# Splitting the last attention pair by query half, with the first half normalised first

## The chip, the cores and the metric

One Trainium2 chip, all 8 cores. Each core computes one sequence of 512 tokens on its own; no data passes between cores. The metric is the device time of the slowest core in microseconds.

## The reference

A pre-norm attention block with 16 heads, then a pre-norm mixture of experts. Cut to what matters:

```
x   = x + attention(layernorm(x))             # (8, 512, 128), 16 heads of 64
y   = layernorm(x)
logits = y @ gate_w.T                          # 8 experts
idx = top_k(logits + beta, 2)
c   = sigmoid(logits) at idx, 0 elsewhere
out = x + shared_expert(y) + sum_e c[e] * down_e(silu(y @ gate_e) * (y @ up_e))
```

All 8 routed experts are computed for all tokens and weighted with c; with the shared expert these are nine, each with 256 hidden channels.

## The kernel before

Values are kept as a high and a low part, and a product is three matmuls (`split3`: high by high, high by low, low by high; L186 to L188). The 512 tokens of a core are 4 tiles of 128; a *half* is 2 tiles, 256 tokens. The program is written by hand for each engine, with semaphores: what an engine does next is the order of the calls in its block, and nothing reorders it.

**Attention** runs over 8 pairs of heads (u = 0 to 7; LAST = 7). A pair has four *pieces* of scores, numbered 0 to 3, in two alternating PSUM buffers (scores0, scores1). For each piece TensorE writes the scores (`pe_scores`, L420 and L421), ScalarE takes the exponential twice (L698 in f32, L699 in f16), and GpSimd or VectorE subtracts to get the low part (`p_low`, L712). Then TensorE forms the weighted sums of V (`pe_pv`, 24 matmuls for 2 tiles of queries), VectorE divides by the row sum (`dve_norm`, L770 and L773), TensorE transposes. In the last pair a piece is one head and one query half. `piece(i)` gives (head, half) as (i // 2, i % 2): head 0 first, both halves, then head 1. The score matmuls need, per head, a row of negated maxima that SyncE brings by DMA (`put_m`, m_row).

**The tail of the attention** (`pe_tail`, `dve_tail`) fits the output projections of earlier pairs (`pe_y`) between the last pair's weighted sums. Then, per half j: `pe_tail_ot` transposes the last pair's output (L613), ScalarE adds a bias (`act_oc`, L725, tile raw), yT (residual and earlier projections, made by `dve_ya`, L783) is transposed into PSUM (L647), and `pe_tail_x2` adds the last projection there in f32 (L622). This is the new x by tokens.

**The second normalisation** works on it in groups 2 and 3 (first and second half): `ln_stats` (L202) and `ln_aggr` (L207) on VectorE, `ln_rstd` (L213, L215) on ScalarE, `ln_norm` (L220) on VectorE, `ln_transpose` (L226) on TensorE, then the high part (L231 on ScalarE for group 2, L235 on VectorE for group 3) and the low part (L239). `keep_warm` (L341) is a run of transposes of the identity that nobody reads.

**Logits, routing, experts.** `logits(pe, j)` computes half j's logits with six small products. When both halves are there ScalarE takes a tanh (L1275), and VectorE runs the routing chain: L1161 to L1183, small steps on eleven lines, with the first expert's product (L1157) among them; the last step, L1183, raises the semaphore s_rw. TensorE waits for s_rw in expert 1 before it transposes the routing weights (L933, after that expert's second gate product); GpSimd waits for s_rw before its first subtraction (L982). Each expert has a gate and an up product for each of 2 blocks of 128 hidden channels, then the down product (L954 to L956). L898 broadcasts an expert's weights. SiLU is L1282 on ScalarE.

Of the kernel before, what the change touches and what calls it, by code (L numbers as in the profile page):

```python
# [18 lines left out]
P = 128  # L19
L = 512  # L20
D = 128
HD = 64
NPAIR = 8
# [16 lines left out]
def build_program():  # L40
# [15 lines left out]
    with ctx:  # L56
# [266 lines left out]

        LOW_VECTOR = [4 * LAST - 1, 4 * LAST, 4 * LAST + 3]
# [84 lines left out]
        def pe_scores(pe, u, i):  # L409
            h, half = piece(i)  # L410
# [173 lines left out]
        def pe_tail_pv(pe, h, j):  # L584

            n = 2 * h + j
# [21 lines left out]
        def pe_tail_ot(pe, j):  # L608
            pe.wait_ge(s_on, 2 * LAST + 3 + j)
# [6 lines left out]
        def pe_tail_x2(pe, j):  # L616

            pe.wait_ge(s_oc, j + 1)
# [6 lines left out]
        def pe_tail(pe):  # L625
# [12 lines left out]
            pe_tail_pv(pe, 0, 1)  # L638
            pe_y(pe, 2)
            pe_tail_pv(pe, 1, 0)  # L640
            pe_y(pe, 3)
            pe_y(pe, LAST - 1)
            pe_tail_pv_last(pe)
            pe_tail_ot(pe, 0)
            for t in range(KT):
                pe.wait_ge(s_ya, t // HT + 1)
                pe.matmul(x2_bank[t // HT][:, (t % HT) * D:(t % HT + 1) * D], yT[:, t * P:(t + 1) * P], ident[:, :],  # L647
                          is_transpose=True, start=(t % HT == 0), stop=False)
            pe_tail_ot(pe, 1)
# [31 lines left out]
        def prob_at(u, i, part):  # L681

            h, half = piece(i)
# [7 lines left out]
        def act_exp(act, u, i):  # L691

            n, h = 4 * u + i, piece(i)[0]
# [85 lines left out]
        def dve_ya(dve):  # L779
            dve.wait_ge(s_y, LAST - KEPT)  # L780
            dve.wait_ge(s_xt, 16)
            for j in range(2):
                dve.scalar_tensor_tensor(out=yT[:, HALF[j]], in0=x_bank[:, HALF[j]], scalar=bias[:, 3 * NPAIR:],  # L783
                                         in1=yT[:, HALF[j]], op0=ALU.add, op1=ALU.add).then_inc(s_ya, 1)
# [52 lines left out]
        def dve_tail_norm(dve, h, j):  # L837
            dve_norm(dve, LAST, h, tail_o_bank[2 * h + j][:, 0:HT * (HD + 1)], slice(j * HT, (j + 1) * HT), 2 * LAST + 2 * h + j)

        def dve_tail(dve):  # L840
# [10 lines left out]
            for j in range(2):  # L851
                dve.wait_ge(s_x2, j + 1)
# [516 lines left out]
```

## Time and profile before

| | |
|---|---|
| median of 3 runs | 166.49 us (166.44 to 167.71) |
| profiled execution | 166.54 us |
| its span, slowest core (core 4) | 164.8 us |
| spans of all cores | 164.1 to 164.8 us |
| granted TensorE clock, mean of a core | 0.997 to 1.000 |
| TensorE busy | 157.6 us, 96% of the span |
| VectorE, ScalarE, GpSimd busy | 119.3, 119.3, 117.6 us |

The span runs from a core's first to its last instruction. All times within the trace are counted from the span's start, on core 4 unless another core is named. Busy matmuls overlap, so the start of the next matmul tells more than the length of one. A row's bracket is the engine's idle time before it, and who ended it.

### The profile page before, as it was taken

How to read it: one execution, taken by the hardware profiler on the slowest of the kernel's cores; microseconds unless marked ns; L12 is line 12 of the kernel's file. 1: busy time of each engine (PE TensorE's matmuls, PEld its weight loads, DVE VectorE, ACT ScalarE, POOL GpSimd, SP SyncE). 2: the span in 40 equal slices, each digit the busy share in tenths (PEclk: the TensorE clock that was granted, in tenths of full speed). 3: DMA queues.
4: the chain of work that ended last, by engine and by line, in shares of the span. 5: the costliest groups of instructions: out<-in, count | busy, mean ns of one | idle time of the engine just before them, and what ended most of it. 6: DMA issues, size and time to landing. Idle time of an engine off the chain costs nothing.

```text
span 164.8 us, 3695 instructions; the slowest of 8 cores (164.1 to 164.8 us)
## 1 busy us (share of the span) xinstructions
PE 157.6 (96%) x1414; PEld 121.1 (74%) x1414; DVE 119.3 (72%) x207; ACT 119.3 (72%) x167; POOL 117.6 (71%) x83
## 2 busy tenths in 40 slices
PE   6989999999999999999999999999999999999992
PEld 6856678668568668668667668978697868888872
DVE  6656965876966976976867866447856999898683
ACT  3576987799988889979978986881647457575550
POOL 5139995996989999997997579691406466757661
PEclk9999999999999999999999999999999999999999
DMA  6396696591793784892893894600000000000001
GB/s 82 79 261 220 132 230 120 115 229 42 186 213 87 190 209 90 204 218 62 217 220 71 222 225 112 187 0 0 6 0 2 0 0 4 0 0 0 0 0 64
DMA packets 7489, 17.72 MB, mean 108 GB/s; under 512 B 1272, under 2 KB 2096, under 8 KB 7472
## 3 DMA queue, kind: packets, MB, share of 16 engines
q1 hardware_dynamic: 7472, 17.49, 45.1%
q8 instruction: 11, 0.18, 0.4%
q14 instruction: 6, 0.05, 0.1%
HBM read 6.18 MB, written 0.26 MB: 39 GB/s over the span
## 4 chain that ended last, share of the span: by engine, by line
PE 79%; DVE 9%; ACT 4%; DMA 3%; issue 2%; POOL 2%; DVEq 0%; ACTq 0%
PE scores L420 9%; PE scores L421 7%; PE scores L188 5%; PE scores L186 5%; PE scores L187 5%; PE ox_bank L432 4%; PE ox_bank L433 4%; PE ox_bank L434 4%; PE ox_bank L186 4%; PE ox_bank L376 3%; PE qk_bank L376 3%; PE ox_bank L188 2%; PE ox_bank L187 2%; DVE mx L751 2%; PE ox_bank L954 2%
## 5 line engine op out<-in xcount | busy, mean ns | idle before, releaser
L712 POOL TENSOR_TENSOR prob<-e,prob 128x1024 f16<-128x1024 f32 x29 | 62.2, 2152 | 12.2 <-ACT prob L699 11.8
L698 ACT ACTIVATE e<-scores 128x1024 f32<-128x1024 f32 x31 | 31.8, 1027 | 8.2 <-PE scores L421 5.7
L982 POOL TENSOR_TENSOR qk<-prob,qk 128x512 fp32r<-128x512 f32 x16 | 21.9, 1375 | 17.7 <-ACT qk L976 9.9
L699 ACT ACTIVATE prob<-scores 128x1024 f16<-128x1024 f32 x31 | 31.9, 1028 | 0.0
L420 PE MATMUL scores<-qk 128*128 128x512 f32 (+1 forms) x64 | 25.4, 405 | 0.3 <-DMA qk<-m_row 0.3
L432 PE MATMUL ox_bank<-v_hl,prob 128*128 128x65 f16 x224 | 22.9, 193 | 0.2 <-DVE mx L751 0.2
L421 PE MATMUL scores<-qk 65*128 65x512 f32 (+1 forms) x64 | 23.0, 369 | 0.0
L433 PE MATMUL ox_bank<-v_hl,prob 128*128 128x64 f16 x224 | 22.8, 195 | 0.0
L434 PE MATMUL ox_bank<-v_hl,prob 128*128 128x65 f16 x224 | 22.7, 192 | 0.0
L432 PEld LDWEIGHTS ox_bank<-v_hl,prob 128*128 128x128 f16 x224 | 20.5, 96 | 2.9 <-DVE mx L751 1.8
L751 DVE TENSOR_REDUCE mx<-qk_bank 128x2 f32<-128x1024 f32 x15 | 18.3, 1222 | 3.6 <-PE qk_bank L376 3.6
L433 PEld LDWEIGHTS ox_bank<-v_hl,prob 128*128 128x128 f16 x224 | 20.7, 97 | 0.1
L434 PEld LDWEIGHTS ox_bank<-v_hl,prob 128*128 128x128 f16 x224 | 20.8, 99 | 0.0
L751 DVE TENSOR_REDUCE mx<-ox_bank 128x2 f32<-128x1024 f32 x13 | 15.9, 1226 | 4.8 <-PE ox_bank L376 4.3
L420 PEld LDWEIGHTS scores<-qk 128*128 128x128 f32 x64 | 12.1, 189 | 7.2 <-issue 5.9
L976 ACT ACTIVATE qk<-prob 128x512 fp32r<-128x512 f32 x16 | 10.1, 631 | 8.8 <-DVE prob L1157 8.8
L186 PE MATMUL scores<-xT,w_exp 128*128 128x512 f32 (+1 forms) x37 | 14.4, 391 | 0.0
L1282 ACT ACTIVATE e<-scores 128x512 f32<-128x512 f32 x18 | 10.6, 595 | 5.1 <-PE scores L188 5.0
L188 PE MATMUL scores<-xT,w_exp 128*128 128x512 f32 (+1 forms) x37 | 14.2, 383 | 0.0
L187 PE MATMUL scores<-xT,w_exp 128*128 128x512 f32 (+1 forms) x37 | 14.2, 383 | 0.0
L1151 DVE TENSOR_TENSOR e<-qk_bank,e 128x512 f32<-128x512 f32 x16 | 11.0, 687 | 3.1 <-ACT e L1282 2.1
L421 PEld LDWEIGHTS scores<-qk 65*128 65x128 f32 x64 | 12.2, 190 | 1.2
(226 smaller groups left out, 384.5 us busy)
## 6 DMA issues: line engine op xcount, KB each, us to landing
qk<-nat SPq DMA_DIRECT2D x14, 384.0 KB, 3.9
qk<-nat SPq DMA_DIRECT2D x42, 128.0 KB, 3.8
raw<-experts SPq DMA_DIRECT2D x9, 384.0 KB, 3.8
raw<-wv SPq DMA_DIRECT2D x1, 512.0 KB, 5.1
raw<-wqk SPq DMA_DIRECT2D x1, 512.0 KB, 7.7
raw<-wo SPq DMA_DIRECT2D x1, 512.0 KB, 8.7
xn<-x SPq DMA_DIRECT2D x2, 128.0 KB, 2.4
raw<-wqk SPq DMA_DIRECT2D x1, 256.0 KB, 6.9
```

The costliest lines, as they stand in the source:

```text
L186: pe.matmul(out_ap, sta_hi, mov_hi, start=start, stop=False)
L187: pe.matmul(out_ap, sta_hi, mov_lo, start=False, stop=False)
L188: return pe.matmul(out_ap, sta_lo, mov_hi, start=False, stop=stop)
L420: pe.matmul(dst, k1[:, u % 2, h, ts], q1[:, u % 2, h, qs], start=True, stop=False)
L421: last = pe.matmul(dst, k2[0:R, u % 2, h, ts], q2[0:R, u % 2, h, qs], start=False, stop=True)
L432: pe.matmul(dst, hi, v[:, 0:HD + 1], start=(t == 0), stop=False)
L433: pe.matmul(dst[:, 0:HD], hi, v[:, HD + 1:], start=False, stop=False)
L434: last = pe.matmul(dst, lo, v[:, 0:HD + 1], start=False, stop=(t == KT - 1))
L698: act.activation(e32[:, i % 2, :], s_bank[i % 2][:, :], ACT.Exp, scale=SCALE)
L699: act.activation(prob_at(u, i, 0), by_tile(u, s_bank[i % 2][:, :]), ACT.Exp, scale=SCALE).then_inc(s_exp, 1)
L712: eng.tensor_tensor(prob_at(u, i, 1), by_tile(u, e32[:, i % 2, :]), prob_at(u, i, 0), ALU.subtract).then_inc(lows, 1)
L751: dve.reduce_max(out, max_pair(u, j)[:, :].rearrange("p (b k) -> p b k", b=2), AX.X).then_inc(s_mx, 1)
```

## The change

In the last pair the pieces are numbered by query half (`piece_of`): head 0 and head 1 of the first half, then of the second. The weighted sums, the divisions and the transposes follow that order. The first half's transposes of the output move ahead of two earlier projections, and its residual comes before the second half's transposes. VectorE and ScalarE finish group 2's normalisation before they take up group 3's scaling. TensorE's program loses both `keep_warm` runs of the tail; the first half's logits and the first-half columns of the first expert's four products stand around group 3's transposes, and the second half's logits and columns come after them.

```diff
+        def piece_of(u, i):
+
+            return piece(i) if u < LAST else (i % 2, i // 2)
...
         def pe_tail_pv(pe, h, j):
 
-            n = 2 * h + j
+            n = 2 * j + h
...
         def pe_tail_ot(pe, j):
-            pe.wait_ge(s_on, 2 * LAST + 3 + j)
+            pe.wait_ge(s_on, 2 * LAST + 2 + 2 * j)
...
         def pe_tail_x2(pe, j):
 
+            pe.wait_ge(s_ya, j + 1)
+            for t in range(j * HT, (j + 1) * HT):
+                pe.matmul(x2_bank[j][:, (t % HT) * D:(t % HT + 1) * D], yT[:, t * P:(t + 1) * P], ident[:, :],
+                          is_transpose=True, start=(t % HT == 0), stop=False)
...
             pe_y(pe, 1)
-            pe_tail_pv(pe, 0, 1)
+            pe_tail_pv(pe, 1, 0)
             pe_y(pe, 2)
-            pe_tail_pv(pe, 1, 0)
+            pe_tail_ot(pe, 0)
             pe_y(pe, 3)
             pe_y(pe, LAST - 1)
+            pe_tail_pv(pe, 0, 1)
             pe_tail_pv_last(pe)
-            pe_tail_ot(pe, 0)
-            for t in range(KT):
-                pe.wait_ge(s_ya, t // HT + 1)
-                pe.matmul(x2_bank[t // HT][:, (t % HT) * D:(t % HT + 1) * D], yT[:, t * P:(t + 1) * P], ident[:, :],
-                          is_transpose=True, start=(t % HT == 0), stop=False)
+            pe_tail_x2(pe, 0)
             pe_tail_ot(pe, 1)
-            pe_tail_x2(pe, 0)
             pe_tail_x2(pe, 1)
+            ln_transpose(pe, 2)
             pe.wait_ge(s_osp, 1)
             pe.matmul(x_bank[:, :], wo[:, LAST, 0], oT[:, 0], start=True, stop=False)
             pe.matmul(x_bank[:, :], wo[:, LAST, 1], oT[:, 0], start=False, stop=False)
-            keep_warm(pe, quarter[2], 7)
-            ln_transpose(pe, 2)
+            pe.wait_ge(s_gs, 3)
+            pe.wait_ge(s_xl, 3)
+            logits(pe, 0)
+            wait_split(pe, 0)
+            up_gate(pe, 0, 0, HALF[0])
+            ln_transpose(pe, 3)
+            up_gate(pe, 0, 1, HALF[0])
+            up_value(pe, 0, 0, HALF[0])
+            up_value(pe, 0, 1, HALF[0])
             pe.wait_ge(s_osp, 2)
             pe.matmul(x_bank[:, :], wo[:, LAST, 0], oT[:, 1], start=False, stop=False)
-            ln_transpose(pe, 3)
-            keep_warm(pe, quarter[2], 3)
...
         def act_exp(act, u, i):
 
-            n, h = 4 * u + i, piece(i)[0]
+            n, h = 4 * u + i, piece_of(u, i)[0]
...
-            dve_tail_norm(dve, 0, 1)
-            p_low(dve, LAST, 3)
-            dve_tail_norm(dve, 1, 0)
-            dve_ya(dve)
+            dve_tail_norm(dve, 1, 0)
+            p_low(dve, LAST, 3)
+            dve_ya(dve, 0)
+            dve_ya(dve, 1)
+            dve_tail_norm(dve, 0, 1)
             dve_tail_norm(dve, 1, 1)
...
         def up_first(pe):
 
-            wait_split(pe, 0)
-            up_gate(pe, 0, 0, HALF[0])
             pe.wait_ge(s_xl, 4)
             logits(pe, 1).then_inc(s_lg, 1)
-            up_gate(pe, 0, 0, HALF[1]).then_inc(m_g, 1)
-            up_value(pe, 0, 0).then_inc(m_u, 1)
-            up_gate(pe, 0, 1).then_inc(m_g, 1)
-            up_value(pe, 0, 1).then_inc(m_u, 1)
+            for k in range(MT):
+                up_gate(pe, 0, k, HALF[1]).then_inc(m_g, 1)
+                up_value(pe, 0, k, HALF[1]).then_inc(m_u, 1)
...
-                for j in range(2):
-                    ln_rstd(act, 2 + j)
+                ln_rstd(act, 2)
                 xT_high(act, 2)
+                ln_rstd(act, 3)
```

TensorE's queue from the second half's residual products to the first half's logits. Names: raw is the last pair's output with its bias, oT and wo_s the last projection, ident,xn a transpose of the normalised x, ident alone a filler, gsp,xT the logits. Before:

```order
L622 MATMUL scores1<-raw 128x128 x2
L653 MATMUL ox_bank<-oT,wo_s 128x512
L654 MATMUL ox_bank<-oT,wo_s 128x512
L341 MATMUL scores1<-ident 128x128 x7
L226 MATMUL scores0<-ident,xn 128x128 x2
L658 MATMUL ox_bank<-oT,wo_s 128x512
L226 MATMUL ox_bank<-ident,xn 128x128 x2
L341 MATMUL scores1<-ident 128x128 x3
L186 MATMUL qk_bank<-gsp,xT 128x8
```

And after:

```order
L630 MATMUL scores1<-raw 128x128 x2
L226 MATMUL scores0<-ident,xn 128x128 x2
L658 MATMUL ox_bank<-oT,wo_s 128x512
L659 MATMUL ox_bank<-oT,wo_s 128x512
L186 MATMUL qk_bank<-gsp,xT 128x8
```

The fillers are gone; the second half's transposes and the third projection matmul have left this stretch for a later place.

TensorE's queue from the first expert's first half-width product on (xT,w_exp), up to the first row of the second half's logits. Before:

```order
L186 MATMUL scores0<-xT,w_exp 128x256
L187 MATMUL scores0<-xT,w_exp 128x256
L188 MATMUL scores0<-xT,w_exp 128x256
L186 MATMUL qk_bank<-gsp,xT 128x8
L187 MATMUL qk_bank<-gsp,xT 128x8
```

And after, of each product the first of its three matmuls:

```order
L186 MATMUL scores0<-xT,w_exp 128x256
...
L226 MATMUL ox_bank<-ident,xn 128x128 x2
L186 MATMUL scores0<-xT,w_exp 128x256
...
L186 MATMUL scores1<-xT,w_exp 128x256
...
L186 MATMUL scores1<-xT,w_exp 128x256
...
L670 MATMUL ox_bank<-oT,wo_s 128x512
L186 MATMUL qk_bank<-gsp,xT 128x8
```

Ahead of the second half's logits there now stand two transposes, three more half-width products and one projection matmul.

VectorE's queue in the second normalisation; qk_bank holds the first half of the new x, scores the second. Before:

```order
L202 BN_STATS stats<-scores 128x6 x2
L207 BN_AGGR mv<-stats 128x2 x2
L220 TENSOR_SCALAR xn<-qk_bank,mv,rstd 128x128 x2
L220 TENSOR_SCALAR xn<-scores,mv,rstd 128x128 x2
L239 TENSOR_TENSOR xT<-scores,xT 128x256
L235 CAST xT<-ox_bank 128x256
L239 TENSOR_TENSOR xT<-ox_bank,xT 128x256
```

And after:

```order
L220 TENSOR_SCALAR xn<-qk_bank,mv,rstd 128x128 x2
L202 BN_STATS stats<-scores 128x6 x2
L207 BN_AGGR mv<-stats 128x2 x2
L239 TENSOR_TENSOR xT<-scores,xT 128x256
L220 TENSOR_SCALAR xn<-scores,mv,rstd 128x128 x2
L235 CAST xT<-ox_bank 128x256
L239 TENSOR_TENSOR xT<-ox_bank,xT 128x256
```

The first half's scaling moved ahead of the second half's statistics, and its low part ahead of the second half's scaling.

## Rows read from the trace of the kernel before

**Rows 1.** Busy time by stretch: window, length, PE, PEld, DVE, ACT, POOL, clock, DMA.
```profile
125.60:160.00 34.40, 33.82 (x150) 27.20 (x149) 29.09 (x42) 21.13 (x37) 22.60 (x18) 1.00 0.00 1
```

**Rows 2.** Timeline of TensorE up to the logits: start, us, engine, instruction.
```profile
100.64 0.36 PE L420 MATMUL scores<-qk 128*128 128x256 f32 x1 [0.29 <-DMA qk<-m_row]
...
106.22 0.37 PE L420 MATMUL scores<-qk 128*128 128x256 f32 x1
...
113.27 0.20 PE L599 MATMUL scores<-v_hl,prob 128*128 128x65 f16 x1
...
114.80 0.44 PE L613 MATMUL qk_bank<-ident,xn 128*128 128x128 f32 x2
115.07 0.63 PE L622 MATMUL qk_bank<-raw 128*128 128x128 f32 x4
115.80 0.71 PE L622 MATMUL scores<-raw 128*128 128x128 f32 x4
...
117.05 0.93 PE L341 MATMUL scores<-ident 128*128 128x128 f32 x7
...
119.35 0.24 PE L186 MATMUL qk_bank<-gsp,xT 128*128 128x8 f32 x1
...
120.45 0.17 PE L186 MATMUL qk_bank<-gsp,xT 128*128 128x8 f32 x1
...
121.03 0.36 PE L186 MATMUL scores<-xT,w_exp 128*128 128x256 f32 x1
```

**Rows 3.** Timeline of TensorE in the experts.
```profile
123.53 0.39 PE L186 MATMUL scores<-xT,w_exp 128*128 128x512 f32 x1
...
125.57 0.60 PE L933 MATMUL ox_bank<-ident,wv_s 128*128 128x128 f32 x4
...
132.77 0.50 PE L954 MATMUL ox_bank<-qk,w_exp 128*128 128x512 f32 x1 [0.25 <-POOL qk L982]
```

**Rows 4.** Timeline of VectorE.
```profile
104.33 0.18 DVE L770 RECIPROCAL rec<-qk_bank 128x4 f32<-128x4 f32 x1 [2.40 <-PE qk_bank L434]
...
115.73 0.50 DVE L202 BATCH_NORM_STATS2 stats<-qk_bank 128x6 f32<-128x128 f32 x2 [0.99 <-PE qk_bank L622]
...
117.24 0.70 DVE L220 TENSOR_SCALAR xn<-qk_bank,mv,rstd 128x128 f32<-128x128 f32 x2
...
118.78 0.42 DVE L239 TENSOR_TENSOR xT<-scores,xT 128x256 fp32r<-128x256 f32 x1
...
121.51 0.19 DVE L1161 TENSOR_TENSOR route<-qk_bank,first_s 128x32 f32<-128x32 f32 x1 [1.52 <-ACT route L1275]
...
122.43 0.69 DVE L1157 TENSOR_TENSOR prob<-scores,e 128x512 f32<-128x512 f32 x1 [0.32 <-PE scores L188]
...
124.85 0.19 DVE L1183 TENSOR_TENSOR wv_s<-route,wv_s 128x32 fp32r<-128x32 f32 x1
```

**Rows 5.** Timeline of ScalarE.
```profile
103.71 1.03 ACT L698 ACTIVATE e<-scores 128x1024 f32<-128x1024 f32 x1
104.61 1.04 ACT L699 ACTIVATE prob<-scores 128x1024 f16<-128x1024 f32 x1
...
116.88 0.20 ACT L215 ACTIVATE rstd<-logvar 128x2 f32<-128x2 f32 x1
...
121.67 0.60 ACT L1282 ACTIVATE e<-scores 128x512 f32<-128x512 f32 x1 [0.27 <-PE scores L188]
```

**Rows 6.** Timeline of GpSimd.
```profile
105.73 4.61 POOL L712 TENSOR_TENSOR prob<-e,prob 128x1024 f16<-128x1024 f32 x2 [1.24 <-ACT prob L699]
...
125.12 2.55 POOL L982 TENSOR_TENSOR qk<-prob,qk 128x512 fp32r<-128x512 f32 x2 [7.34 <-DVE wv_s L1183]
```

**Rows 7.** Timeline of SyncE's queue: the last pair's two shift rows.
```profile
98.80 1.30 SPq L877 DMA_DIRECT2D qk<-m_row  x2
```

**Rows 8.** Busy time by stretch on core 7, after its last matmul.
```profile
162.00:163.00 1.00, 0.00 (x0) 0.00 (x0) 0.00 (x0) 0.00 (x0) 0.00 (x0) 1.00 0.48 170
163.00:164.00 1.00, 0.00 (x0) 0.00 (x0) 0.00 (x0) 0.00 (x0) 0.00 (x0) 0.64 0.27 92
```

More of the change, by code:

```diff
@@ L409, in pe_scores @@
         def pe_scores(pe, u, i):
-            h, half = piece(i)
+            h, half = piece_of(u, i)
             wait(pe, s_exp, 4 * u + i - 1)
@@ L681, in prob_at @@
         def prob_at(u, i, part):
-            h, half = piece(i)
+            h, half = piece_of(u, i)
             if u < LAST:
@@ L777, in dve_norm_head, with dve_ya @@
             dve_norm(dve, u, h, bank[:, 0:KT * (HD + 1)], slice(0, KT), 2 * u + h)
-        def dve_ya(dve):
+        def dve_ya(dve, j):
             dve.wait_ge(s_y, LAST - KEPT)
             dve.wait_ge(s_xt, 16)
-            for j in range(2):
-                dve.scalar_tensor_tensor(out=yT[:, HALF[j]], in0=x_bank[:, HALF[j]], scalar=bias[:, 3 * NPAIR:],
-                                         in1=yT[:, HALF[j]], op0=ALU.add, op1=ALU.add).then_inc(s_ya, 1)
+            dve.scalar_tensor_tensor(out=yT[:, HALF[j]], in0=x_bank[:, HALF[j]], scalar=bias[:, 3 * NPAIR:],
+                                     in1=yT[:, HALF[j]], op0=ALU.add, op1=ALU.add).then_inc(s_ya, 1)
         def dve_unit_first(dve):
@@ L837, in dve_tail_norm @@
         def dve_tail_norm(dve, h, j):
-            dve_norm(dve, LAST, h, tail_o_bank[2 * h + j][:, 0:HT * (HD + 1)], slice(j * HT, (j + 1) * HT), 2 * LAST + 2 * h + j)
+            dve_norm(dve, LAST, h, tail_o_bank[2 * j + h][:, 0:HT * (HD + 1)], slice(j * HT, (j + 1) * HT), 2 * LAST + 2 * j + h)
         def dve_tail(dve):
@@ L845, in dve_tail @@
             dve_ol(dve, LAST - 1)
+            dve_tail_norm(dve, 1, 0)
+            p_low(dve, LAST, 3)
+            dve_ya(dve, 0)
+            dve_ya(dve, 1)
             dve_tail_norm(dve, 0, 1)
-            p_low(dve, LAST, 3)
-            dve_tail_norm(dve, 1, 0)
-            dve_ya(dve)
             dve_tail_norm(dve, 1, 1)
-            for j in range(2):
-                dve.wait_ge(s_x2, j + 1)
-                ln_stats(dve, 2 + j)
-                ln_aggr(dve, 2 + j)
-            for j in range(2):
-                ln_norm(dve, 2 + j)
+            dve.wait_ge(s_x2, 1)
+            ln_stats(dve, 2)
+            ln_aggr(dve, 2)
+            ln_norm(dve, 2)
+            dve.wait_ge(s_x2, 2)
+            ln_stats(dve, 3)
+            ln_aggr(dve, 3)
             xT_low(dve, 2)
+            ln_norm(dve, 3)
             xT_high_vector(dve)
@@ L1269, in _ @@
                     act_oc(act, j)
-                for j in range(2):
-                    ln_rstd(act, 2 + j)
+                ln_rstd(act, 2)
                 xT_high(act, 2)
+                ln_rstd(act, 3)
                 act.preload_act_table_set("silu_and_others")
@@ L1316, in _ @@
                 pe_tail(pe)
-                pe.wait_ge(s_gs, 3)
-                pe.wait_ge(s_xl, 3)
-                logits(pe, 0)
                 up_first(pe)
```

## The prediction

> **What bounds the kernel now.** I read the stretch table first. From 125.6 to 160.0 us TensorE is busy for 33.82 of 34.40 us at granted clock 1.00 [rows 1]: whatever delays it at 125.6 reaches the end undiminished, unless one of its few waits there absorbs it. So the change is worth what it does to the moment at which TensorE leaves the head of the second part. There I read each engine's timeline. TensorE's own queue is nearly gapless from 106 to 125.6, but not all of it is work: seven filler transposes take 0.93 us at 117.05, three more follow before the logits at 119.35, and the residual products of the second half wait for ScalarE until 115.80 [rows 2]. These are what an overlap can win. The same rows show what it can lose. VectorE's routing chain starts at 121.51, after the logits' second half (120.45), and its last step ends at 124.85 + 0.19 = 125.04; TensorE's transposes of the routing weights, which wait for it, start at 125.57 [rows 2 to 4]. The routing has only 0.5 us of slack. Behind it there is none: GpSimd sits idle 7.34 us for the chain's last step and starts 0.1 us after it [rows 6], and the path from the transposed weights over VectorE, ScalarE and GpSimd comes back to TensorE at 132.77, where the profile names GpSimd for a 0.25 us wait [rows 3]. A later routing therefore delays everything.
>
> **The sum is made against the profiled execution**, 166.54 us outside with a span of 164.8 on its slowest core; the median of the three runs is 166.49, so 0.05 us is all that lies between them. A measurement here can tell a change of about 1% (1.7 us) from none.
>
> **Part 1, pieces by query half.** Piece 1 now belongs to head 1. Its exponential overwrites head 1's probabilities, so ScalarE now waits for the last weighted sums of the pair before, which VectorE gets at 104.33; ScalarE started this piece at 103.71 [rows 4, 5]. It starts 0.64 later; its second activation starts 0.90 after the first and lasts 1.04, so it ends at 106.3. Behind it on ScalarE stands piece 2's exponential, which started at about 106.2 anyway: nothing there. TensorE's fourth block of scores needs the same buffer and started at 106.22 [rows 2]: 0.13 us late. GpSimd's two subtractions (105.73, 2.3 each) [rows 6] move by 0.6, to 111.0; the first is then done at 108.7, where ScalarE's last exponential of the part wants it, so that costs 0.1 on ScalarE, covered by the products TensorE has until 113.3. Head 1's shift row is now needed at TensorE's second block of scores, 101.7, instead of the third. SyncE issues the two rows from 98.80 within 1.30 us [rows 7], and TensorE's wait for the first ended at 100.64, 1.84 after the start of its issue [rows 2]; the second, 0.65 behind, lands by about 101.3. TensorE's first block of eight score matmuls fills it till 101.7 even so. I cost it at 0; the bounds are 0 and, should it land with the expert loads behind it, 1 us.
>
> **Part 2, the first half's residual earlier.** Two transposes now stand ahead of the last piece, 0.27 us by the pair at 114.80; it starts at 113.27 + 0.13 + 0.27 = 113.67 [rows 2]. It holds TensorE 0.75 us, then come two transposes of yT (0.25) and the first half's four residual instructions; in the kernel before VectorE had these 0.66 after their start (115.07 to 115.73) [rows 2, 4]. So statistics of the first half start at 114.42 + 0.25 + 0.66 = 115.33 instead of 115.73. The bias step on ScalarE (needed 111.9) and the two yT additions on VectorE (done at 114.0) are covered. The second half gets later: its transposes followed 1.53 after the last piece's start and its residual products 1.00 after that, so these start at 116.20 instead of 115.80 and end at 116.9.
>
> **Part 3, normalising half by half.** The scale of the first half was ready at 116.88 + 0.20, 1.35 after its statistics began [rows 4, 5]; now 116.68. VectorE then scales at once, without the second half's statistics ahead: 116.75 to 117.45 (0.70) instead of 117.24 to 117.94. TensorE transposes by 117.9 (a pair lasts 0.44 by the row at 114.80, and the first of the two starts before the scaling's end), ScalarE copies in about 0.4, and the low part needs 0.42 as in the row at 118.78 [rows 2, 4]: 118.75, so the logits' first half starts at **118.87** instead of 119.35, 0.48 us earlier. VectorE's second-half statistics (0.8) fit before that low part. TensorE meanwhile has the two 512-column products only; the ten fillers are gone, but most of their time comes back as idle time. The next scaling, of the second half, runs from 118.9 to 119.6, so only the logits and the first product really lie beside it.
>
> **Part 4, what now stands ahead of the second half's logits.** In the kernel before, they started 1.10 after the first half's (119.35 to 120.45): six small products and one 256-column product of three. Now there stand in addition two transposes (0.27), three more 256-column products (0.44 for the first, 0.34 each for the other two, half of the 0.68 that (125.57 - 123.53)/3 gives) and one 512-column matmul (0.23): 1.62 us [rows 2, 3]. They start at 118.87 + 1.10 + 1.62 = **121.59**, 1.14 later than 120.45. VectorE's copy and low part of the second half take 0.4 each after the transposes at 120.2 and are done by 121.4: covered, narrowly.
>
> **Part 5, TensorE's work is the same, and the routing is late.** After these logits (0.58) the four half products take 0.46 + 3 x 0.34, and the second expert starts at 123.65 against 123.53. So 0.48 won at the head has become 0.12 lost: the moved transposes and the matmul, which stood beside fillers, are now in line, and the two kinds of products are the same columns. Without the routing TensorE would reach the weight transposes at 125.69. The routing starts 1.14 later; it contains the first product of VectorE, which now waits for SiLU instead of TensorE. SiLU started at 121.67, 0.2 after the gate product of 121.03 was through [rows 2, 5]; now 121.59 + 0.58 + 0.46 + 0.18 = 122.8, and with its 0.60 the product starts at 123.46 against 122.43 [rows 4]. That is 1.03 later, and the rest of the chain has no wait in it: its last step ends at 126.07. TensorE starts the transposes at 126.13 instead of **125.57: 0.56 us later**. Covers for this I find none: GpSimd starts 1.03 later, which pushes one down product by 0.1 to 0.2, but the wait at 132.77 hides that, and the path through the transposed weights carries 0.56 to there. Sum: 166.54 + 0.56 = **167.1 us**. With the errors of the small terms (0.1 to 0.2 each, the narrow cover in part 4, 0 to 0.1 on ScalarE) its own range is 166.7 to 167.6.
>
> **Rivals.** (a) *The routing is hidden.* If the logits' second half starts early enough or the chain is shorter than it looks, TensorE loses only the 0.12: 166.6, or 166.1 if its 0.13 of part 1 and some of the idle time vanish too. Against it: for the chain to be ready at 125.7 the logits must start at about 121.1, yet 1.62 us of products are queued ahead of them in one program order. For it: 0.5 us of slack, and all my times of the head are worked from pieces. Chance 0.18. (b) *The last pair starts later:* head 1's shift row lands late or the exponential's new wait costs more, on top of the forecast, 0.3 to 1 us before 113; then 167.4 to 168.1, 167.8 in the middle. Chance 0.12. (c) *The clock falls, on the slower side.* With the fillers gone TensorE idles about 0.3 us before 116.2, 0.5 around the first half's transposes and 0.6 before 118.87, and then 0.4 before 126.1. In this trace it falls where TensorE has stopped altogether: on core 7 it runs nothing from 162 on, the granted clock is still 1.00 from 162 to 163 and 0.64 from 163 to 164 [rows 8], that is full rate (2.4 GHz) turning to half rate (1.2 GHz). The gaps here are far shorter than that silence, but they are several. The price would be up to the length of the matmuls run at half rate, between the 1.1 us around the logits and the 4.9 us from 119 to 124: 3 us, 170.1. It decides as soon as one gap pattern lets the clock go. Chance 0.06. The Trainium skill, TensorE: Matmul & The Clock Gate, Part 1, says that "the default state is throttled, and activity releases the throttle"; by that rule removing ten fillers in a waiting stretch speaks against this change. (d) *The halves don't really overlap, and the gain comes from elsewhere,* for instance from VectorE's subtraction no longer colliding with GpSimd: 165.6 at best, as TensorE can win no more than the fillers and waits. Chance 0.04. The forecast keeps 0.60.
>
> **How the numbers follow.** Predicted 167.1. Leaving out (c) and most of (d), the range is 166.1 to 168.1: it holds the forecast's own range, (a) and (b). Faster by over 1% (below 164.8) needs more than the fillers: 0.02. Slower by over 1% (above 168.2) is (c) and a tail of (b): 0.09. Within 1%: 0.89.
>
> **What would show it.** Right: the first half's statistics near 115.3; the logits' first half near 118.9 after 0.5 us of idle TensorE; the second half near 121.6; VectorE's last routing step near 126.1; TensorE waiting about 0.4 us for it ahead of the weight transposes where there was no wait; a constant shift of 0.5 to 0.6 after 133. Wrong: no wait there, or a granted clock under 1.00 between 116 and 128, or a wait on the shift row near 101.7.

## The result, and the profile of the changed kernel

The changed kernel takes 169.19 us (median of 5 runs, 168.49 to 171.11); the kernel before took 166.44 us beside it (166.32 to 167.71). The ratio is 1.0105, 95% interval 1.0056 to 1.0155: slower by 1.7 us by the ratio, and outside the range of the prediction. The two medians lie 2.75 us apart, more than the ratio says: medians of so few runs also carry the late starters told of below. Timed again later, in 12 runs, it gave 169.03 us and 1.0111 (1.0070 to 1.0151). Runs over 1.5% above the fastest of their kernel are left out of all ratios and counts: the one of 171.11 us here, and with some kernels a rare one of about 181 to 184 us, in which the cores of a die have a clock of 0.82 to 0.94.

The profiled execution took 168.49 us. I read its cores first. The view gives the span of each core and its mean granted TensorE clock.

```profile
core 0: 166.6 us, clock 0.990
core 1: 164.9 us, clock 0.999
core 2: 166.7 us, clock 1.000
core 3: 164.5 us, clock 1.000
core 4: 166.5 us, clock 0.990
core 5: 166.4 us, clock 1.000
core 6: 164.5 us, clock 1.000
core 7: 165.2 us, clock 0.999
```

Four cores are near 165 and four near 166.5, and the four late ones have two causes. Cores 0 and 4 have a lower clock. Cores 2 and 5 have none: they reach the last pair's first scores at 102.27 and 101.73 us, the other six between 100.06 and 100.78. Kernels that don't contain the change show such late starters as well (below). I therefore take the **tail** of a core, its span less the start of the last pair's first scores, which leaves the start out:

| kernel, profiled execution | tails at mean clock 0.995 and above, us | tails below 0.995, us |
|---|---|---|
| before | 63.85 to 64.17 (8 cores), median 64.07 | none |
| after | 64.34 to 64.67 (6), median 64.43 | 66.05, 66.20 |

So the changed kernel has lost two things in the tail: 0.4 us in the median of the full-clock cores, and 1.6 to 1.8 us more on two cores. Since the chip's time is that of its slowest core, one such core is enough, unless a late starter is later still, as core 2 is in this execution.

**The loss of every core** is read on core 3, which ran at full clock. To compare a time with the rows of before, take off the start of its own first scores, 100.07 here and 100.64 in [rows 2]. TensorE (start, us, engine, instruction, idle time before it with its releaser):

```profile
100.07 0.36 PE L424 MATMUL scores<-qk 128*128 128x256 f32 x1 [0.24 <-DMA qk<-m_row]
...
105.82 0.39 PE L424 MATMUL scores<-qk 128*128 128x256 f32 x1
...
115.54 0.71 PE L630 MATMUL scores<-raw 128*128 128x128 f32 x4 [0.35 <-ACT raw L735]
116.53 0.65 PE L226 MATMUL scores<-ident,xn 128*128 128x128 f32 x2 [0.28 <-DVE xn L220]
...
118.20 0.24 PE L186 MATMUL qk_bank<-gsp,xT 128*128 128x8 f32 x1 [0.56 <-DVE xT L239]
...
120.83 0.17 PE L186 MATMUL qk_bank<-gsp,xT 128*128 128x8 f32 x1
...
122.94 0.40 PE L186 MATMUL scores<-xT,w_exp 128*128 128x512 f32 x1
...
125.46 0.66 PE L945 MATMUL ox_bank<-ident,wv_s 128*128 128x128 f32 x4 [0.29 <-DVE wv_s L1192]
```

The logits' first half starts at 18.13 after the scores, against 18.71; the second half at 20.76 against 19.81; the second expert's products at 22.87 against 22.89. The transposes of the routing weights start at 25.39 against 24.93, and now behind a wait of 0.29 us for VectorE that was not there in [rows 2, 3]. VectorE, ScalarE and GpSimd on the same core:

```profile
114.68 0.50 DVE L202 BATCH_NORM_STATS2 stats<-qk_bank 128x6 f32<-128x128 f32 x2 [0.20 <-PE qk_bank L630]
...
116.06 0.73 DVE L220 TENSOR_SCALAR xn<-qk_bank,mv,rstd 128x128 f32<-128x128 f32 x2 [0.60 <-ACT rstd L215]
...
122.79 0.69 DVE L1166 TENSOR_TENSOR prob<-scores,e 128x512 f32<-128x512 f32 x1 [0.29 <-ACT e L1291]
...
125.22 0.19 DVE L1192 TENSOR_TENSOR wv_s<-route,wv_s 128x32 fp32r<-128x32 f32 x1
```
```profile
103.83 1.03 ACT L708 ACTIVATE e<-scores 128x1024 f32<-128x1024 f32 x1 [0.59 <-PE qk_bank L438]
...
122.06 1.32 ACT L1291 ACTIVATE e<-scores 128x512 f32<-128x512 f32 x2 [0.27 <-PE scores L188]
```
```profile
105.85 4.25 POOL L722 TENSOR_TENSOR prob<-e,prob 128x1024 f16<-128x1024 f32 x2 [1.88 <-ACT prob L709]
...
125.49 2.56 POOL L991 TENSOR_TENSOR qk<-prob,qk 128x512 fp32r<-128x512 f32 x2 [7.97 <-DVE wv_s L1192]
```

The chain's last step is at 25.15 instead of 24.21 [rows 4], 0.94 later; GpSimd follows it 0.27 behind as before [rows 6]. From the weight transposes on TensorE is busy for 34.36 of 34.54 us on this core (125.46 to 160), so the delay stays to the end. Some way behind stands a down product of a later expert, here on core 3 of before, whose first scores are at 100.39, and then on core 3 of after:

```profile
136.29 0.39 PE L954 MATMUL ox_bank<-qk,w_exp 128*128 128x512 f32 x1
```
```profile
136.52 0.39 PE L963 MATMUL ox_bank<-qk,w_exp 128*128 128x512 f32 x1
```

It starts at 36.45 from the scores instead of 35.90, 0.55 later, and TensorE's **last matmul** starts at 61.45 to 61.51 on the six full-clock cores, before at 60.93 to 60.99 and once at 61.11. So TensorE lost 0.5 us. The medians of the tails show 0.4 because what follows the last matmul varies, from 2.9 to 3.2 us, in both kernels. The last matmul is the sharper measure of the two, and the table below gives it too.

**The loss of some cores** is seen by stretch. Core 0 (window, length, busy TensorE, weight loads, VectorE, ScalarE, GpSimd, then the granted clock, DMA share, GB/s):

```profile
116.00:118.00 2.00, 1.71 (x8) 1.02 (x8) 1.38 (x6) 0.79 (x4) 1.89 (x2) 1.00 0.01 4
118.00:120.00 2.00, 1.44 (x13) 1.35 (x12) 1.15 (x3) 1.77 (x4) 0.00 (x0) 0.99 0.00 0
120.00:122.00 2.00, 2.00 (x12) 2.00 (x11) 0.85 (x2) 0.00 (x0) 0.00 (x0) 0.50 0.00 0
122.00:124.00 2.00, 2.00 (x13) 1.90 (x12) 0.08 (x1) 0.20 (x1) 0.00 (x0) 0.66 0.00 0
124.00:126.00 2.00, 2.00 (x15) 1.75 (x14) 1.67 (x15) 1.67 (x3) 0.00 (x0) 1.00 0.00 0
```

Core 1, the first three of the same stretches:

```profile
116.00:118.00 2.00, 1.69 (x8) 1.02 (x8) 1.38 (x6) 0.78 (x3) 1.88 (x2) 1.00 0.01 4
118.00:120.00 2.00, 1.44 (x13) 1.33 (x12) 1.15 (x3) 1.79 (x4) 0.01 (x1) 1.00 0.00 0
120.00:122.00 2.00, 2.00 (x19) 2.00 (x18) 0.85 (x2) 0.00 (x0) 0.00 (x0) 1.00 0.00 0
```

On core 0 the granted clock is 0.50 from 120 to 122 us, TensorE at 1.2 instead of 2.4 GHz, just when its idle time is over and it is busy for 2.00 of 2.00 us with the first expert. The missing share, weighted with its time (0.01, 0.50 and 0.34, times 2 us), is 1.7 us, about the extra of this core's tail (66.05 against a median of 64.43). TensorE's own rows on core 0 show the step:

```profile
119.54 0.28 PE L187 MATMUL scores<-xT,w_exp 128*128 128x256 f32 x1
119.66 0.28 PE L188 MATMUL scores<-xT,w_exp 128*128 128x256 f32 x1
119.78 0.47 PE L226 MATMUL ox_bank<-ident,xn 128*128 128x128 f32 x2
...
120.26 0.41 PE L187 MATMUL scores<-xT,w_exp 128*128 128x256 f32 x1
120.48 0.41 PE L188 MATMUL scores<-xT,w_exp 128*128 128x256 f32 x1
120.69 0.41 PE L186 MATMUL scores<-xT,w_exp 128*128 128x256 f32 x1
```

The same 256-column matmul follows its predecessor after 0.12 us at first and after 0.21 us from 120.26 on, with no wait between them. Core 0 started its last pair at 100.55 us and core 1 at 100.56; the last routing step is at 127.24 us on core 0 and at 125.70 on core 1. Up to the fall the two are alike: TensorE's idle times are 0.35, 0.27 and 0.56 us on core 0 and 0.34, 0.28 and 0.56 on core 1. The same holds for all eight cores, if each is counted from its own first scores: from 15.45 to 19.45 us behind them TensorE is busy for 3.14 or 3.15 of 4 us on every core, and two of the eight fell. No row before the fall tells which core will be hit; over the runs it is a matter of frequency, and so I count cores over all runs that are compared.

### The profile page after: what moved, and what is told of

Its sections match the earlier page's. It is cut to its first block, busy times and chain, and to the rows that moved or that the text cites. A ratio compares the mean times of both kernels' runs of the same rounds, so it can differ in the third digit from the quotient of the medians.

```text
span 166.7 us, 3694 instructions; the slowest of 8 cores (164.5 to 166.7 us)
## 1 busy us (share of the span) xinstructions
PE 158.1 (95%) x1413; PEld 121.2 (73%) x1413; DVE 118.8 (71%) x207; ACT 119.1 (71%) x167; POOL 118.4 (71%) x83
## 4 chain that ended last, share of the span: by engine, by line
PE 79%; DVE 9%; ACT 5%; DMA 3%; issue 2%; POOL 1%; SPq 0%; DVEq 0%; ACTq 0%
PE scores L424 9%; PE scores L425 7%; PE scores L186 5%; PE scores L188 5%; PE scores L187 5%; PE ox_bank L436 4%; PE ox_bank L437 4%; PE ox_bank L438 4%; PE ox_bank L186 3%; PE ox_bank L380 3%; PE qk_bank L380 3%; PE ox_bank L963 2%; PE ox_bank L187 2%; PE ox_bank L188 2%; DMA xn<-x 2%; DVE mx L761 2%
## 5 line engine op out<-in xcount | busy, mean ns | idle before, releaser
L186 PE MATMUL scores<-xT,w_exp 128*128 128x512 f32 (+1 forms) x40 | 15.1, 378 | 0.0
L188 PE MATMUL scores<-xT,w_exp 128*128 128x512 f32 (+1 forms) x40 | 14.7, 368 | 0.0
L187 PE MATMUL scores<-xT,w_exp 128*128 128x512 f32 (+1 forms) x40 | 14.7, 368 | 0.0
```

Source lines behind the costliest of these rows:

```text
L186: pe.matmul(out_ap, sta_hi, mov_hi, start=start, stop=False)
L187: pe.matmul(out_ap, sta_hi, mov_lo, start=False, stop=False)
L188: return pe.matmul(out_ap, sta_lo, mov_hi, start=False, stop=stop)
```

## The experiments

Two theories stood at the start. The **clock**: without the ten fillers the granted clock falls in some executions. The **routing**: the later logits cost 0.5 us on every core. The rival to both was that the late starters, whose first half of the program looks late, are a cost of the change.

Below are the counts of core executions with a mean clock below 0.995, over the timed runs that are compared, and from the profiled execution the medians, over the cores that kept their clock, of the tail and of the start of the last matmul (from the first scores):

| kernel | ratio to before (95%) | below 0.995 | tail, us | last matmul, us |
|---|---|---|---|---|
| before, three sets of runs | 1 | 0 of 624 | 64.07 | 60.97 |
| after | 1.0105 (1.0056 to 1.0155) | 13 of 32 | 64.43 | 61.49 |
| after, again | 1.0111 (1.0070 to 1.0151) | 34 of 96 | 64.36 | 61.48 |
| e1: after, 10 fillers put back | 1.0029 (0.9997 to 1.0060) | 0 of 88 | 64.54 | 61.47 |
| e2: before, 10 fillers out | 1.0136 (1.0095 to 1.0178) | 40 of 48 | 63.87 (one core) | 60.94 (one core) |
| e3: e1, logits' second half earlier | 0.9978 (0.9950 to 1.0007) | 0 of 96 | 64.03 | 61.04 |
| e4: before, logits' second half later | 1.0031 (1.0001 to 1.0061) | 1 of 96 | 64.57 | 61.60 |
| e5: after, 5 fillers | 1.0028 (0.9992 to 1.0063) | 0 of 96 | 64.42 | 61.48 |
| e6: after, the other 5 | 1.0028 (0.9989 to 1.0067) | 0 of 96 | 64.44 | 61.48 |
| e7: e3, products for 5 of the 10 fillers | 1.0023 (0.9984 to 1.0062) | 0 of 88 | 63.98 | 61.02 |
| e8: e7, shorter routing chain | 1.0005 (0.9968 to 1.0042) | 0 of 96 | 64.17 | 61.14 |

### e1: the fillers put back into the changed kernel

```diff
+            if j == 1:
+                keep_warm(pe, quarter[2], 3)
             pe.wait_ge(s_oc, j + 1)
...
             pe_tail_x2(pe, 1)
+            keep_warm(pe, quarter[2], 2)
             ln_transpose(pe, 2)
...
             pe.matmul(x_bank[:, :], wo[:, LAST, 1], oT[:, 0], start=False, stop=False)
+            keep_warm(pe, quarter[2], 5)
             pe.wait_ge(s_gs, 3)
```

> The changed kernel with ten fillers put back, where TensorE now stands still: three ahead of the second half's residual products, two ahead of the first half's transposes, five ahead of the first half's logits. They stand in idle time, so they should cost under 0.1 us. Theory (the removed fillers let the granted clock fall on some cores): clock 1.00 on every core between 116 and 128 us, no core's mean clock under 0.995, and 166.9 to 167.2 us, about 0.5 over the kernel before. Rival (something else in the new order costs the time, and the clock falls anyway): 168.5 to 170 us as the changed kernel, clocks of 0.97 to 0.99 on two or more cores.

Measured: 168.46 us against 167.99 of the kernel before on the same chip, ratio 1.0029. No core of 88 fell, and all tails of the profile lie between 64.42 and 64.68. TensorE on core 3 is now nearly always busy where it had gaps in after, with 1.36 and 1.80 us in the same two stretches there:

```profile
116.00:118.00 2.00, 1.94 (x14) 1.39 (x13) 1.66 (x7) 0.78 (x4) 1.52 (x2) 1.00 0.00 0
118.00:120.00 2.00, 1.99 (x18) 1.78 (x17) 1.06 (x4) 1.42 (x2) 0.00 (x0) 1.00 0.00 0
```

The fillers fit into idle time: the last matmul starts no later than in after, and the 0.1 us by which the tail is longer comes behind it. They take back about 0.8% of the 1.05%; what is left is the 0.5 us of every core. The medians here are higher than the sum of tail and start would give because in 12 of the 88 core executions a core started late (full clock, span over 165.8 us); the kernel before has such cores in 40 of 224 (over 165.4 us). That is why the experiments are compared by their ratios and tails, not by their medians.

### e2: the fillers taken out of the kernel before

```diff
             pe.matmul(x_bank[:, :], wo[:, LAST, 1], oT[:, 0], start=False, stop=False)
-            keep_warm(pe, quarter[2], 7)
             ln_transpose(pe, 2)
...
             ln_transpose(pe, 3)
-            keep_warm(pe, quarter[2], 3)
```

> The kernel before without its ten tail fillers, nothing else changed. They stand ahead of transposes that wait for VectorE, so by the timeline their removal moves no work. Theory: the granted clock falls to half rate on some cores near 117 to 122 us, as in the changed kernel, and the time rises by 1.5 to 4 us, to 168 to 170.5. Rival (the new order with its several short waits is needed as well, or the fall has another cause): 166.3 to 166.6 us with clock 1.00, as before.

Measured: 169.72 us, ratio 1.0136, no better than the whole change; the two intervals overlap. 40 of 48 core executions fell. One of them, core 6 with a span of 167.8 us:

```profile
116.00:120.00 4.00, 3.22 (x17) 1.97 (x15) 3.63 (x14) 2.67 (x6) 1.59 (x2) 0.95 0.00 0
120.00:124.00 4.00, 4.00 (x17) 3.81 (x18) 0.57 (x5) 0.79 (x2) 0.00 (x0) 0.50 0.00 0
124.00:128.00 4.00, 4.00 (x14) 3.12 (x14) 3.04 (x17) 1.61 (x4) 0.86 (x1) 0.69 0.00 0
```

The whole order of before is left as it was, so the fillers alone decide: with them 0 of 624, without them 40 of 48. The longest gaps on that core before the fall were 0.47 and 0.31 us. The one core that kept its clock had a tail of 63.87, within those of before (63.85 to 64.17): on that core, taking them out won nothing that shows, and its last matmul starts at 60.94. It was core 2, and counted from their first scores it and core 6 were busy alike, for 3.22 of the same 4 us. Of the seven that fell, three have tails of 65.40 to 65.50 us and four of 67.06 to 67.26, so a fall cost either about 1.6 or about 3.3 us here.

### e3: the second half's logits earlier

```diff
             logits(pe, 0)
+            ln_transpose(pe, 3)
             wait_split(pe, 0)
             up_gate(pe, 0, 0, HALF[0])
-            ln_transpose(pe, 3)
             up_gate(pe, 0, 1, HALF[0])
             up_value(pe, 0, 0, HALF[0])
-            up_value(pe, 0, 1, HALF[0])
-            pe.wait_ge(s_osp, 2)
-            pe.matmul(x_bank[:, :], wo[:, LAST, 0], oT[:, 1], start=False, stop=False)
...
+            up_value(pe, 0, 1).then_inc(m_u, 1)
+            pe.wait_ge(s_osp, 2)
+            pe.matmul(x_bank[:, :], wo[:, LAST, 0], oT[:, 1], start=False, stop=False)
```

(The fillers of e1 stay in; the last two lines now stand behind the second half's logits.)

> The kernel of e1_fill with the second half's transposes right behind the first half's logits, and the second half's logits ahead of one of the three first-half products and of the last projection matmul, which go behind them. Theory (the routing chain starts too late and TensorE waits for it ahead of the weight transposes): the logits' second half starts about 0.5 us earlier, the wait of 0.3 us ahead of the weight transposes goes, and the time is 0.3 to 0.6 us under e1_fill, 166.4 to 166.7. Rival (the wait is not the bound, another one takes its place within two experts): as e1_fill within 0.1 us.

Measured: 167.67 us, ratio 0.9978. On core 3 the logits' second half starts at 20.21 after the first scores instead of 20.76, and VectorE's last routing step at 24.70 instead of 25.14:

```profile
100.27 0.35 PE L424 MATMUL scores<-qk 128*128 128x256 f32 x1 [0.24 <-DMA qk<-m_row]
```
```profile
124.97 0.19 DVE L1196 TENSOR_TENSOR wv_s<-route,wv_s 128x32 fp32r<-128x32 f32 x1
```

The transposes of the routing weights start at 25.04 from the scores instead of 25.39, and without a wait:

```profile
125.31 0.60 PE L946 MATMUL ox_bank<-ident,wv_s 128*128 128x128 f32 x4
```

The median tail falls from 64.54 to 64.03, which is that of the kernel before, and the last matmul from 61.47 to 61.04, 0.1 from that of before. So the 256-column product and the projection's matmul that stood ahead of the second half's logits, together 0.55 us by these times, are nearly all of what the changed kernel lost on every core. The ratio lies 0.2% under 1 with an interval that holds 1: no gain is shown.

### e4: the kernel before with its second half's logits behind four half products

```diff
             up_gate(pe, 0, 0, HALF[0])
+            up_gate(pe, 0, 1, HALF[0])
+            up_value(pe, 0, 0, HALF[0])
+            up_value(pe, 0, 1, HALF[0])
             pe.wait_ge(s_xl, 4)
             logits(pe, 1).then_inc(s_lg, 1)
-            up_gate(pe, 0, 0, HALF[1]).then_inc(m_g, 1)
-            up_value(pe, 0, 0).then_inc(m_u, 1)
-            up_gate(pe, 0, 1).then_inc(m_g, 1)
-            up_value(pe, 0, 1).then_inc(m_u, 1)
+            for k in range(MT):
+                up_gate(pe, 0, k, HALF[1]).then_inc(m_g, 1)
+                up_value(pe, 0, k, HALF[1]).then_inc(m_u, 1)
```

> The kernel before, fillers kept, but with the first expert's four products in halves as in the changed kernel and the second half's logits behind all four first-half ones. This is the change's part 4 alone, without the earlier first half and without the new piece order. Theory: the second half's logits start 1.0 us later, the routing chain ends 0.9 later, its slack of 0.5 is used up and TensorE waits 0.3 to 0.5 us ahead of the weight transposes: 166.8 to 167.1 us, clock 1.00. Rival (a late routing is hidden): 166.4 to 166.6.

Measured: 168.40 us, ratio 1.0031, median tail 64.57, the same as e1. On core 3, whose first scores stand at 100.07, the last routing step is at 25.27 from there, 1.06 later than in [rows 4]:

```profile
125.34 0.19 DVE L1185 TENSOR_TENSOR wv_s<-route,wv_s 128x32 fp32r<-128x32 f32 x1
```

TensorE now waits ahead of the weight transposes:

```profile
125.59 0.66 PE L933 MATMUL ox_bank<-ident,wv_s 128*128 128x128 f32 x4 [0.28 <-DVE wv_s L1185]
```

This is the kernel before with nothing but the routing delayed, and its last matmul starts 0.63 us later, where every core of the changed kernel lost 0.5. The routing theory holds, in place and nearly in size. The 95% interval of the ratio alone (1.0001 to 1.0061) would hardly show it. One core of 96 fell here, with a span of 167.4 us, although all ten fillers stand in their places: they make a fall rare, they do not rule it out.

### e5 and e6: half of the fillers, in either place

```diff
+            keep_warm(pe, quarter[2], 5)
             pe.wait_ge(s_gs, 3)
```

is all of e5: five fillers just ahead of the logits. e6 has the other five lines of e1, three before the second half's residual products and two before the first half's transposes, and not these.

> The changed kernel with only the last five of e1_fill's ten fillers, those ahead of the first half's logits. TensorE then stands still about 0.35 us ahead of the residual products, 0.3 ahead of the first transposes, and little ahead of the logits. Theory A (the clock falls by how much TensorE idles in the whole stretch, and the longest gap weighs most): clock 1.00 on all cores or nearly, 167.0 us. Theory B (every gap is needed to be filled): clock falls on some cores as in the changed kernel, 168 to 169.

> The changed kernel with only the first five of e1_fill's fillers, in the two gaps of about 0.3 us before 116.6. The gap of 0.6 us ahead of the logits stays empty. Theory A (the longest gap weighs most): the clock still falls on a core now and then, fewer than in the changed kernel, 167.2 to 168.5. Theory B (what counts is the sum of idle time): about the same as e5_fillC.

Measured: 168.08 and 168.50 us against 167.74, both with ratio 1.0028, and no core of 96 fell in either. Five fillers in either place are enough, even though e6 leaves the longest gap as it was, here on its core 3:

```profile
118.17 0.24 PE L186 MATMUL qk_bank<-gsp,xT 128*128 128x8 f32 x1 [0.56 <-DVE xT L239]
```

The falls that theory A expected of e6 did not come. e5 keeps the clock with the two short gaps left, e6 with the long one left, so no gap of those rows lets the clock go by itself. Which is the least number that holds it was not tried.

### e7: work in place of fillers

```diff
-            keep_warm(pe, quarter[2], 5)
+            pe.wait_ge(s_xh, 3)
+            wait_split(pe, 0)
+            up_high(pe, g_bank[0], slice(0, P))
+            up_high(pe, u_bank[0], slice(M, M + P))
             pe.wait_ge(s_gs, 3)
...
-            wait_split(pe, 0)
-            up_gate(pe, 0, 0, HALF[0])
+            up_rest(pe, g_bank[0], slice(0, P))
+            up_rest(pe, u_bank[0], slice(M, M + P))
             up_gate(pe, 0, 1, HALF[0])
-            up_value(pe, 0, 0, HALF[0])
+            up_value(pe, 0, 1, HALF[0])
...
-            up_value(pe, 0, 1).then_inc(m_u, 1)
+            up_value(pe, 0, 1, HALF[1]).then_inc(m_u, 1)
```

The four 256-column matmuls of the first expert that need only the high part of xT run while VectorE still makes the low part. The other five fillers of e1, ahead of the residual products and of the first transposes, stay in.

> The kernel of e3_early, but the gap ahead of the first half's logits holds work instead of five fillers: the two of three matmuls of the first gate and the first up product that need only the high part of x (4 x 0.12 us); their third matmuls come after the second half's transposes. TensorE's queue behind the logits gets 0.5 us shorter. If TensorE bounds the stretch up to the weight transposes and the routing has slack again, 0.3 to 0.5 us under e3_early and under the kernel before: 166.0 to 166.3 us. If the routing bounds it, as e3_early: 166.5.

Measured: 167.92 us, ratio 1.0023; median tail 63.98 against 64.03 of e3. No core of 88 fell, but e6 shows that the five fillers that stay are enough for that; whether the work alone keeps the clock is not shown. It saves nothing that can be measured, as the last matmul starts at 61.02 instead of 61.04: the last routing step stands at 24.68 from the first scores, 24.70 in e3, and GpSimd behind it at 24.95 and 24.97. TensorE's products were not what these two waited for, and the theory missed.

### e8: the first product taken out of the routing chain

```diff
                 dve.wait_ge(s_rt, n)
-                product(0, 0)
                 for t in range(KT):
...
+                product(0, 0)
                 product(0, 1)
                 dve.wait_ge(s_ct, 1)
```

and on TensorE the weight transposes stand ahead of the second expert's value products.

> The kernel of e7_high with the first expert's product on VectorE moved out of the routing chain, behind its last step, and with expert 1's two up products on TensorE behind the transposes of the routing weights, so that the product is not missed there. In e7_high the chain's last step started 24.7 us after the last pair's first scores and TensorE waited for it for 0.1 to 0.2 us. Theory (the routing chain bounds e7_high): the last step comes about 0.9 us earlier, 23.8, the weight transposes about 0.6 earlier, and an undisturbed core's span falls by 0.3 to 0.6, to 163.9 to 164.1; the time falls below the kernel before's by 0.2 to 0.5 us. Rival (GpSimd and ScalarE, which get the first product later, bound the down products and give it back): span 164.4 to 164.6.

Measured: 167.84 us against 167.83, ratio 1.0005; median tail 64.17 and last matmul 61.14, not earlier than in e7 but 0.1 to 0.2 later: the theory missed, and the rival holds. The routing did end earlier: core 3's first scores stand at 100.98, so the last step at 124.82 is at 23.84, 0.84 before e7. The time comes back on the other engines:

```profile
124.82 0.19 DVE L1209 TENSOR_TENSOR wv_s<-route,wv_s 128x32 fp32r<-128x32 f32 x1
124.93 1.28 DVE L1184 TENSOR_TENSOR prob<-scores,e 128x512 f32<-128x512 f32 x2
```
```profile
126.42 2.53 POOL L1009 TENSOR_TENSOR qk<-prob,qk 128x512 fp32r<-128x512 f32 x2 [7.99 <-ACT qk L1003]
```

GpSimd now waits for ScalarE's copy of the first product, not for the routing, and starts at 25.44 from the scores, 0.49 later than in e7. The down products need what it makes, and ahead of two of them TensorE waits 0.20 and 0.27 us for GpSimd on this core, so a shorter routing chain bought with a later first product gains nothing. The first product ahead and the rest of the chain shortened otherwise was not tried.

### The changed kernel once more

> The changed kernel itself once more, on the same chip and beside the same runs of the kernel before as e8_route. Theory (two independent parts): the cores whose mean clock stays at 0.995 or more have a median span 0.5 to 0.6 us over the kernel before's, and about one core execution in three has a lower clock and ends 1.5 to 3 us later, which sets the slowest core in most runs. Rival (the clock of its five earlier runs was that chip's): no low clock here, and a ratio of 1.003 as e1_fill.

Measured: 169.03 us (168.34 to 170.80), ratio 1.0111, on the chip of e5 to e8. 34 of 96 core executions fell, at least one in each of the 12 runs. In the profiled one four cores have tails of 65.95, 65.96, 65.99 and 68.73 us. The last is core 5, with a span of 169.0:

```profile
118.00:120.00 2.00, 1.44 (x8) 1.39 (x8) 1.15 (x3) 1.73 (x4) 0.00 (x0) 0.71 0.00 0
120.00:122.00 2.00, 2.00 (x10) 2.00 (x10) 0.78 (x2) 0.00 (x0) 0.00 (x0) 0.50 0.00 0
...
128.00:130.00 2.00, 2.00 (x8) 1.65 (x7) 1.29 (x5) 1.17 (x2) 1.13 (x1) 0.73 0.00 0
```

The clock stays at 0.50 in all stretches from 120 to 128. This core lost 4.4 us, more than twice what the others did, and its run took 170.80.

**The late starters** are no cost of the change. They stand in the kernel before (40 of 224 core executions, at full clock), and in the profiled executions of e2 (core 3, first scores at 102.10), e3 (core 7, 102.27), e4 (core 0, 101.89) and e6 (core 2, 102.32), while the tails of the last three are those of their neighbours. But they do share in the time: in 7 of the 16 compared runs of the changed kernel the slowest core is a late starter at full clock, in the other 9 it is one whose clock fell, and all runs above 169.1 us are among these 9. What makes a core start late is open.

## Why the prediction was wrong

The forecast's chain of steps describes the core that kept its clock, and there it holds. On 47 of 128 core executions rival (c) came true, and one such core set the chip's time in 9 of the 16 compared runs. With the clock kept (e1) the change costs a ratio of 1.0029, the forecast's size; the other 0.8%, some 1.3 us, is the clock. The sum also started from 166.54, an execution without a late starter, while the kernel before takes 167.7 to 168.0 us beside the experiments. That part of the 2.1 us between 167.1 and 169.19 is not the change's, and the range had no room for it either.

- **The step that failed** is in part 3: the ten fillers "are gone, but most of their time comes back as idle time". I counted them as time only, and there that is right (at most 0.03 us at the last matmul, by e1 and e2). Their worth was the clock. Rival (c) named it and its place, at 0.06. What spoke against it was core 7's silence [rows 8], with the clock at 1.00 from 162 to 163 while TensorE ran nothing. That row says nothing of several short gaps, and the trace of before, with its fillers, has no such stretch to read. The runs put it at 13 of 32 and 34 of 96 core executions, which with eight cores is nearly every run. Of its price, 1.1 to 4.9 us with 3 in the middle, 1.6 to 1.8 was measured on five of the six fallen cores of the two profiles of the changed kernel and 4.4 on the sixth, and in e2 about 1.6 or 3.3. The rule of the Trainium skill (TensorE: Matmul & The Clock Gate, Part 1) that activity is what releases the throttle spoke against the change. e2 agrees with it, with 40 of 48 against 0 of 624.
- **Part 1**, right. The fourth block of scores is at 5.75 after the first instead of 5.58, 0.17 late (forecast 0.13); ScalarE's piece 1 starts 0.69 later (0.64), GpSimd's subtractions 0.69 (0.6). TensorE waits nowhere near 101.7 for the second shift row.
- **Part 2**, right. The first half's statistics start 0.48 earlier (forecast 0.40), the second half's residual products 0.31 later (0.40). The wait for ScalarE that I read ahead of these products at 115.80 is hardly one: the row before it ends at 115.70 [rows 2]. In after it is 0.35.
- **Part 3**, in its times right: the logits' first half 0.58 earlier (0.48), since the scaling starts 0.61 earlier (0.49); TensorE waits 0.56 for them. Its cost of the fillers is the step above.
- **Part 4**, right in sign, 0.19 too high: the logits' second half is 0.95 later (forecast 1.14). 0.10 of that comes from part 3, the rest is the way between the two halves, 2.63 us instead of 2.72.
- **Part 5**, right. First product of VectorE 0.93 later (1.03), last routing step 0.94 (1.03), weight transposes 0.46 (0.56) behind a wait of 0.29 (0.4), and the shift behind 133 us is 0.55 (0.5 to 0.6). The 0.12 us said to be lost by the second expert's start was not: it is 0.02 earlier. e4 shows the step by itself, at 1.0031; the forecast's 0.56 of 166.54 is 1.0034, and e1, the change with its fillers, gave 1.0029.
- **The rivals.** (a), the hidden routing, would have needed the second half's logits near 121.1, which is 20.46 from the first scores. e3 and e7 have them at 20.21, and there the wait is gone and the last matmul within 0.1 us of before. (b), the last pair starting later, did not happen: the first scores of the full-clock, not late cores stand at 100.06 to 100.78, before at 100.22 to 100.68. (d), a gain from elsewhere: the collision it named did move, and no gain is seen (last section).

Whether a smaller step, the pieces by half alone, gains or loses anything was not tried. No kernel here beats the one before beyond doubt; e3, the change with fillers and earlier logits, cannot be told from it by the ratio.

## What to carry to other kernels

Instructions that only fill a wait can be what keeps the clock: when an edit takes them out, price the matmuls behind them at half rate on the slowest of all cores, and leave fillers in the waits that come in their place; five of 0.11 us each were enough here. An overlap that fills idle time on the busiest engine must not stand in line ahead of the chain that engine waits for next, here the routing with 0.5 us of slack. With eight cores look at the clock of every core over many runs: the profile page is that of one core, and its clock row here reads 9 in all 40 slices while the chip lost 1%.

## What the runs showed that I had not expected

**The clock falls in a stretch in which TensorE is busy most of the time, and takes one of two like cores.** On core 0 of after it was busy for 3.15 of the 4 us before 120, with gaps of at most 0.56 us; on core 6 of e2 for 3.22 of 4. The clock then stays at 0.50 although TensorE is busy without a gap, on core 0 from 120 until some way into the stretch from 122 to 124, and on core 5 of the changed kernel's second profile through all stretches from 120 to 128. And it is no certainty: core 1 of after, and core 2 of e2, had the same gaps and the same busy time at the same distance from their first scores, and kept 1.00.

**Moving a collision moves its price.** VectorE's subtraction of piece 3 before, on core 3:

```profile
110.62 2.00 DVE L712 TENSOR_TENSOR prob<-e,prob 128x1024 f16<-128x1024 f32 x1
```

and after, with GpSimd's cast beside it:

```profile
110.48 1.22 DVE L722 TENSOR_TENSOR prob<-e,prob 128x1024 f16<-128x1024 f32 x1
```
```profile
110.50 2.09 POOL L1109 CAST nat<-sel 128x1024 fp32r<-128x1024 f32 x1
```

In before the cast started 0.12 us ahead of the subtraction and took 1.04 us; in after it starts 0.02 behind and takes 2.09. Whoever starts second takes longer, by 0.78 and 1.05 us, about the time of the other, which agrees with the Trainium skill (SBUF — State Buffer), by which the port pair that the two share is held by one of them for a whole instruction. From the first scores the subtraction ended 0.6 us earlier, at 11.63 instead of 12.23 on core 3 of both; the first half's statistics came 0.48 earlier where the steps of part 2, which leave the collision out, had 0.40. Whether the 0.08 comes from it is not shown; in after VectorE waits 0.79 us for TensorE right behind the subtraction, so there the time saved is idle time.
